# Node stages of a two-part graph network rewritten: windows of 192 edges per 128 nodes, sums with the channels on the partitions

## The diff under test

The one function for all node layers becomes `first_layer` (layer 0) and `conv_layer` (layers 1 and 2), unrolled over all halves. A tile is now 128 nodes with a window of 192 edges, loaded as 96 partitions of two edges; there are four windows a half instead of two. The operands of the sums are swapped, so that channels lie on the partitions and nodes on the columns; scales and biases per channel become per-partition operands, or rows of a product. Layer 0 makes `x` and the first `z` with one product by a combined matrix of 193 columns, and keeps `z` in SBUF (`z_res`), where the convolutions take their self-loop term from; the bias enters as a 97th row of the window. In the convolutions SyncE, not GpSimd, stores the gathered rows. The one-hots of a half are one instruction in layer 0 and four in the convolutions. Tables are read and written in pieces of one node's 384 B instead of two nodes' 768 B. In the edge stage only small set-up work changes. The second path for windows that are too small (flag 1) is left out here.

```diff
-WINDOW = 3
-WIN = WINDOW * P
+WIN = 3 * P
+SPAN = XP * XW          # 96 * 2 edges
+AHEAD = 3 * COLS
...
-def node_layer(nc, sb, sem, pair, ctx, layer, ...):
...
+def first_layer(nc, sb, sem, pair, ctx, groups, chunks, ...):
+    win = sb("win", [XP, WS, HALF, XW, R])                  # WS = 3
+    numbers = sb("numbers", [XP, HALF * XW, P])
+    y = sb("y", [C + 2, 2, COLS])
...
+        def loads(h):                                       # SyncE
+            lows = [sp.value_load(lo_i[0:1, h * HALF + u:h * HALF + u + 1], ...) for u in range(HALF)]
+            if h >= WS:
+                sp.wait_ge(summed, h - WS + 1)
+            for u, low in enumerate(lows):
+                sp.dma_start(win[:, s, u], rows[bass.ds(low, SPAN), :].rearrange("(p w) c -> p w c", w=XW)).then_inc(win_in[s], 16)
...
+            sp.dma_start(xc[0:C, x, :], a["xT"][0:C, h * COLS:(h + 1) * COLS]).then_inc(xc_in[x], 16)
+        def stores(h):                                      # SyncE: x1_tab and z_tab
...
+        def hots(h):                                        # VectorE
+            V.scalar_tensor_tensor(hot[0:XP, h % 2], wide(win[:, h % WS].rearrange("p u w c -> p (u w) c")[:, :, DST], P), float(h * COLS),
+                                   numbers[:], ALU.subtract, ALU.is_equal).then_inc(hot_set, 1)
+        def sums_and_x(h):
+            V.scalar_tensor_tensor(y[0:C + 1, h % 2], ps_a[h % 2][0:C + 1, :], msx[:, 0:1], xc[:, h % XS, :], ALU.mult, ALU.add)
+        def add_own(h):
+            V.scalar_tensor_tensor(y[0:C, h % 2], own[:, h % 2], nsc[:, 0:1], y[0:C, h % 2], ALU.mult, ALU.add)
+        def scales_of(h): # two reciprocals, two products, one scalar_tensor_tensor on 128x4
+        def high_z(h):    # two tensor_scalar of 128x96: half of z_res
+        def statistics(h): # four bn_stats of 128x96
+        def moments(h):    # four bn_aggr
...
+        def sum_edges(h):                                   # TensorE
+            for u in range(HALF):
+                for w in range(XW):
+                    last = T.matmul(ps_a[h % 2][0:C + 1, u * P:(u + 1) * P], win[:, h % WS, u, w, 0:C + 1], hot[0:XP, h % 2, u * XW + w, :],
+                                    start=(w == 0), stop=(w == XW - 1))
+        def own_features(h):
+            T.matmul(ps_h[h % 2][0:C, :], w_node[:], xc[:, h % XS, :], start=True, stop=True)
+        def products(h):
+            for u in range(HALF):
+                last = T.matmul(of_tile(h, u), y[:, h % 2, u * P:(u + 1) * P], comb[:], start=True, stop=True)
...
+def conv_layer(nc, sb, sem, pair, ctx, layer, ...):
+    GS, WS, XS, OS = 3, 3, 3, 2
+    @block.gpsimd
+    def _(pool):
+        for g in range(groups):
+            if g >= GS:
+                pool.wait_ge(rows_in[g % GS], 16 * (g // GS))
+            for u in range(2 * HALF):
+                c = g * 2 * HALF + u
+                nc.gpsimd.indirect_dma_start(g_rows[:, g % GS, u, :], None, z_of,
+                                             bass.IndirectOffsetOnAxis(ends_i[:, 0, c:c + 1], axis=0)).then_inc(gathered[g % GS], 16)
...
+        def store(g):                                       # SyncE
+            sp.wait_ge(gathered[g % GS], 16 * 2 * HALF * (g // GS + 1))
+            sp.dma_start(rows[g * 2 * COLS:(g + 1) * 2 * COLS, 0:C].rearrange("(u p) c -> p u c", p=P), g_rows[:, g % GS]).then_inc(rows_in[g % GS], 16)
...
+        def loads(h):
+            lows = [sp.value_load(lo_i[0:1, h * HALF + u:h * HALF + u + 1], ...) for u in range(HALF)]
+            if h >= WS:
+                sp.wait_ge(summed, h - WS + 1)
+            for u, low in enumerate(lows):
+                sp.dma_start(win[0:XP, s, u], rows[bass.ds(low, SPAN), :].rearrange("(p w) c -> p w c", w=XW)).then_inc(win_in[s], 16)
+            if layer == 2:
...
+                sp.dma_start(x_rows[:, x], x1_tab[h * COLS:(h + 1) * COLS, :].rearrange("(t p) c -> p t c", p=P)).then_inc(x_in[x], 16)
+
+        for g in range(groups + 1):
+            if g < groups:
+                with sp.If(flag == 0):
+                    store(g)
+                sp.wait_ge(rows_in[g % GS], 16 * (g // GS + 1))
+            if g >= 1:
+                for k in range(2):
+                    loads(2 * (g - 1) + k)
...
+        def hots(h):                                        # VectorE
+            for u in range(HALF):
+                V.scalar_tensor_tensor(hot[0:XP, h % 2, u * XW:(u + 1) * XW], wide(win[0:XP, s, u, :, DST], P), float((h * HALF + u) * P),
+                                       rowwise(iota_f[0:XP, :], XW), ALU.subtract, ALU.is_equal).then_inc(hot_set, XW)
...
+        def sum_edges(h):                                   # TensorE
+            for u in range(HALF):
+                to = ps_s[s][0:C, u * P:(u + 1) * P]
+                T.matmul(to, z_res[:, h * HALF + u, :], ident[:], start=True, stop=False)
+                T.matmul(to, win[0:C + 1, h % WS, u, 0, 0:C], hot[0:C + 1, s, u * XW, :], start=False, stop=False)
+                last = T.matmul(to, win[0:XP, h % WS, u, 1, 0:C], hot[0:XP, s, u * XW + 1, :], start=False, stop=True)
+        def next_rows(h): # layer 1: four products of the prelu's 96x128 columns with w2
+        def rows_back(h): # layer 2: eight products that turn the relu parts back to nodes on partitions
...
+        def bias_scale(h):                                  # ScalarE's queue
+            act.dma_start(hot[C:C + 1, h % 2, 0::XW, :], sq_tab[h * HALF:(h + 1) * HALF, :].unsqueeze(0)).then_inc(sq_in[h % 2], 16)
```

More of the change, by code:

```diff
@@ L348, in flag_of_tiles, with centred_weights @@
                     step(V.tensor_copy(flag_i[:], bad[0:1, 0:1]))
-                    for b in range(his):
-                        step(V.tensor_scalar(tab[:, 4, b:b + 1], part_f[:], float(WIN // 2), float(area + b * P * WIN // 2), ALU.mult, ALU.add))
+                    step(V.tensor_scalar(tab[:, 4, :], tab[:, 9, :], SPAN / P, float(area), ALU.mult, ALU.add))
                     step(V.tensor_tensor(tab[:, 5, :], tab[:, 4, :], tab[:, 3, :], ALU.subtract))
                     step(V.scalar_tensor_tensor(tab[:, 6, :], tab[:, 5, :], bad[:, 0:1], tab[:, 3, :], ALU.mult, ALU.add))
[L354 to L362, removed]
+                    step(V.tensor_copy(tab_i[:, :, 2], tab[:, 6, :]), "windows")
+                def centred_weights():
+                    dve.wait_ge(p_w1, 1)
+                    step(V.tensor_copy(ident_w1[:, C:], ps_s[0:C, 32:32 + C]))
                 def nth_of(b, i):
@@ L425, in one_block @@
                                 flag_of_tiles()
+                            elif i == 8:
+                                centred_weights()
                         else:
@@ L711, in messages @@
                         T.matmul(ps_s[:, 16:17], ones[:], bad[:, 0:1], start=True, stop=True).then_inc(p_bad, 1)
+                    if peeled(it) and it == 1 and s == 3:
+                        pe.wait_ge(steps, when["windows"])
+                        T.matmul(ps_s[0:C, 32:32 + C], centre[:], w1[:], start=True, stop=True).then_inc(p_w1, 1)
                 edge_sums(pe, messages, 1, looped=False)
@@ L793, in _ @@
                 act.wait_ge(stored, 16 * (groups + 3))
-        for layer in range(3):
+        with ExitStack() as c3:
+            z_res = c3.enter_context(nc.sbuf_tensor("z_res", [P, chunks, C], F32))
             with ExitStack() as c2:
-                node_layer(nc, maker(c2, f"l{layer}_"), *semaphores(c2, f"l{layer}_"), c2, layer, groups, chunks,
-                           a, out, rows, area, z_tab, x1_tab, bank, iota_f, part_f, ident, base, ends_i, lo_i,
-                           pool_sems.get(layer), flag_i, w_node, (w1, w2), rowp, dinv)
@@ L803, in before @@
[L803 to L810, removed]
+                first_layer(nc, maker(c2, "l0_"), *semaphores(c2, "l0_"), c2, groups, chunks, a, rows, area, z_tab[0], x1_tab, bank,
+                            iota_f, part_f, lo_i, flag_i, w_node, comb, msx, nsc, z_res, sqs, dinv)
@@ new lines, in build_program, with whole_sums @@
+            for layer in (1, 2):
+                with ExitStack() as c2:
+                    conv_layer(nc, maker(c2, f"l{layer}_"), *semaphores(c2, f"l{layer}_"), c2, layer, groups, chunks, a, out, rows, area,
+                               z_tab[layer - 1], z_tab[1] if layer == 1 else None, x1_tab, sq_tab, bank, iota_i, iota_f, part_f, ident,
+                               ends_i, lo_i, pool_sems[layer], flag_i, w2, z_res, sqs, dinv)
+def whole_sums(nc, sp, part, groups, chunks, area, rows, big, sums, pad_rows, big_in, big_acc, big_out):
+    with sp.Fori(0, chunks) as t:
+        with sp.Fori(0, groups) as k:
+            free = sp.snap(t * groups + k + 1)
+            at = sp.snap(k * (2 * COLS))
+            sp.wait_ge(big_acc, free)
+            sp.dma_start(big, rows[bass.ds(at, 2 * COLS), :].rearrange("(p u) c -> p u c", p=P)).then_inc(big_in, 16)
+        summed_all = sp.snap(t * groups + (groups + 1))
+        to = sp.snap(t * SPAN + area)
```

(240 more changed lines are left out.)

756 lines of the change are left out of this document (363 added, 393 removed).

## The computation

```python
def reference(x, src, dst, edge_attr, ...):
    # first part: one message-passing layer
    node = _mlp(x, W_node, b_node, g_node, beta_node)
    edge = _mlp(edge_attr, W_edge, b_edge, g_edge, beta_edge)
    message = _mlp(concat([x[src], x[dst], edge]), W_msg, b_msg, g_msg, beta_msg)
    x = _layernorm(x + segment_sum(message, dst, N) + node)
    # second part: two graph convolutions, self-loops added to src and dst
    dinv = rsqrt(segment_sum(1, dst, N))
    def gcn_conv(h, W, b):
        return segment_sum((h @ W)[src] * (dinv[src] * dinv[dst])[:, None], dst, N) + b
    h = prelu(gcn_conv(x, W1, b1), a)
    h = prelu(gcn_conv(h, W2, b2), a)
    return _layernorm(x + h)
```

## Baseline

| | before |
|---|---|
| time, median of 3 runs (lowest to highest) | 2754.17 us (2746.45 to 2756.67) |
| time of the profiled execution | 2749.21 us |
| its span | 2747.5 us |
| TensorE / VectorE / GpSimd / ScalarE busy | 82% / 71% / 65% / 43% |
| DMA | 424.09 MB, mean 154 GB/s |

### Profiler output for the unedited kernel

How to read it: one execution, slowest core, us unless ns; L and a number is a source line. 1 busy time by engine, 2 the same in 40 slices (tenths; PEclk the granted TensorE clock), 3 DMA queues, 4 the chain that set the end, 5 groups by cost and what they waited for, 6 DMA issues and landing times. The chain is left out here.

```text
span 2747.5 us, 62726 instructions
## 1 busy us (share of the span) xinstructions
PE 2248.8 (82%) x15214; PEld 1974.3 (72%) x15214; DVE 1938.9 (71%) x5645; ACT 1187.5 (43%) x3630; POOL 1773.0 (65%) x1780
## 2 busy tenths in 40 slices
PE   8899999999939999999936888888882777777675
PEld 4588778778728988988926878778772666666564
DVE  8546555666679999999924555555552888888886
ACT  6323223323306666766632444344440444444444
POOL 7677757773015555555548888888826888888881
PEclk9899889999969999999968989899895787777887
DMA  2357656666424444545415666666643777777774
GB/s 63 102 147 166 154 138 159 158 152 145 119 59 148 149 148 149 153 148 153 138 56 159 178 176 176 178 180 174 177 137 94 203 207 203 197 204 199 202 204 124
DMA packets 444538, 424.09 MB, mean 154 GB/s; under 512 B 105617, under 2 KB 390065, under 8 KB 444422
## 3 DMA queue, kind: packets, MB, share of 16 engines
q1 hardware_dynamic: 234292, 224.26, 28.3%
q0 software_dynamic: 51872, 101.51, 15.9%
q10 hardware_dynamic: 158258, 96.93, 12.0%
HBM read 287.05 MB, written 135.43 MB: 154 GB/s over the span
## 5 line engine op out<-in xcount | busy, mean ns | idle before, releaser
L1246 PEld LDWEIGHTS bank<-l_win,l_hot 128*128 128x128 f32 x7056 | 955.4, 215 | 73.4 <-issue 38.5
L933 POOL DMA_INDIRECT l_g_rows<-z,l_idx x784 | 844.0, 1077 | 225.9 <-issue 217.6
L1246 PE MATMUL bank<-l_win,l_hot 128*128 128x96 f32 (+1 forms) x7056 | 942.4, 297 | 0.0
L1068 DVE SCALAR_TENSOR_TENSOR l_hot<-l_win,base,l_numbers 128x768 f32<-128x768 f32 x588 | 614.3, 1046 | 311.7 <-DMA l_win<-rows 311.4
L578 POOL DMA_INDIRECT msg<-in_x,ends_i x392 | 372.1, 949 | 124.4 <-issue 119.2
L1243 PE MATMUL bank<-l_zr,ident 128*128 128x384 f32 x392 | 210.5, 625 | 262.9 <-DVE l_hot L1068 259.3
L1298 ACT ACTIVATE l_acc<-bank,dinv 128x96 f32<-128x96 f32 x784 | 202.3, 340 | 350.5 <-PE bank L1246 350.5
L960 POOL TENSOR_TENSOR l_acc<-l_acc,rowp 128x384 f32<-128x384 f32 x98 | 125.5, 1280 | 323.3 <-ACT l_acc L1285 323.3
L1320 ACT ACTIVATE l_o_rows<-l_acc,l_lift,l_inv 128x96 f32<-128x96 f32 x784 | 302.0, 458 | 59.6 <-DVE l_lift L1107 59.3
L1243 PEld LDWEIGHTS bank<-l_zr,ident 128*128 128x128 f32 x392 | 71.2, 227 | 274.9 <-DVE l_hot L1068 259.4
L388 DVE COPY g_cols<-bank 96x512 f32<-96x512 f32 x98 | 67.3, 687 | 244.7 <-PE bank L689 231.3
(11 more groups left out here) (192 smaller groups left out, 3711.5 us busy)
## 6 DMA issues: line engine op xcount, KB each, us to landing
l_win<-rows SPq DMA_DIRECT2D x588, 147.0 KB
z<-l_z_out ACTq DMA_DIRECT2D x196, 192.0 KB, 2.0
rows<-l_g_rows POOLq DMA_DIRECT2D x98, 384.0 KB
l_zr<-z SPq DMA_DIRECT2D x196, 192.0 KB
shared<-in_x SPq DMA_DIRECT2D x294, 72.0 KB
rows<-msg ACTq DMA_DIRECT2D x49, 392.0 KB
xc<-in_xT SPq DMA_DIRECT2D x98, 192.0 KB
l_xc<-in_xT SPq DMA_DIRECT2D x98, 192.0 KB, 2.9
```

Of the source, the lines that this page charges most:

```text
L933: nc.gpsimd.indirect_dma_start(g_rows[:, s, u, :], None, z_of, bass.IndirectOffsetOnAxis(idx[:, s, u:u + 1], axis=0),).then_inc(gathered[s ...
L1068: V.scalar_tensor_tensor(hot[:, s, j * WINDOW:(j + 1) * WINDOW].rearrange("p w t m -> p w (t m)"), wide(win[:, s, j, :, DST], 2 * P), base ...
L1246: last = T.matmul(ps_a[s % 2][:, u * width:(u + 1) * width], hot[:, s, u // 2 * WINDOW + w, u % 2, :], win[:, s, u // 2, w, 0:width], star ...
```

## On the chip

The kernel now needs 26.2% more time.

| | before | after |
|---|---|---|
| time, median (lowest to highest) | 2755.42 us (2746.45 to 2758.25) | 3474.40 us (3457.68 to 3500.71) |
| ratio to before, 95% interval | | 1.2625 [1.2539, 1.2711] |
| span of the profiled execution | 2747.5 us | 3476.7 us |
| layer 0: first window issued to layer 1's first gather | 802 to 1419: 617 us | 800 to 1958: 1158 us |
| layer 1: to layer 2's first gather | to 2074: 656 us | to 2665: 706 us |

The account below looks back on a forecast made before the run. SyncE was taken to bound both convolutions in GpSimd's place: 2754 + 59 + 103 - 45 = 2871 us, put at 2850 us because the landing may be shorter from SyncE's queue; range 2620 to 2930 us.

Parts of the forecast that it names:

- the term for layer 0: Layer 0: VectorE at 5.7 us a half instead of 6.15, SyncE about as much, -45 us for 98 halves.
- The rest of the sum: Both convolutions: SyncE needs 13.9 and 14.8 us a group against about 12.7, +59 and +103 us.
- the sign: Whole kernel: slower than before, 2850 us against 2754; chance of slower 0.61.
- The price of the landing: Convolutions: SyncE waits for its store's landing before loading anything, 4.68 us plus 0.45 us for the issue.
- The strongest way to the other side: Convolutions: values load faster, landings hide, gathers' 11.05 us bound both layers, 2547 us in all; chance of faster 0.33.

Follow-up runs that it names:

- the run with one instead of four: Against the kernel after, SyncE reads one window start a half in layer 0, not four, and loads all four windows from it; 3270.92 us.

## Review

### Why the prediction was wrong in size, though right in sign

The prediction was 2850 us, slower, because SyncE would take the bound of the convolutions over from GpSimd. Measured were 3474 us, 26% above before.

**The main cause of the outcome is the order of SyncE's queue in layer 0.** There SyncE issues the loads of half i and then waits for the finished rows of half i-3, which VectorE and ScalarE make only behind the one-hots of half i, whose windows have just been issued. So nothing is loaded ahead, each half pays the whole chain of about 12 us, and layer 0 went from 617 to 1158 us. SyncE stood 530 us at this wait. With nothing changed but the stores issued two halves later, it stood 13 us, layer 0 took 651 us and the kernel 2969 instead of 3474.

**The step that failed** is the term for layer 0, where 45 us were to be gained. It compared engines by the sum of their work: VectorE at some 5.7 us a half, SyncE "about as much", hence 5.7. It put SyncE's wait for finished rows at nothing, without a reason, though in the convolutions it did price SyncE's wait at its own store. A sum of work is the time of a stage only where no engine waits in its queue for a result of the work that it feeds. The loops of the kernel after show that SyncE does: the stores of half i-3 stand behind the loads of half i, and VectorE runs the one-hots of half i ahead of the scales of half i-3. The term was off by 541 + 45 = 586 us. Of these, 507 are the wait, which went with the later stores (1158 to 651 us). The other 79 are SyncE's own work, put too low: with the wait gone it is the bound, at about 6.5 us a half, not 5.7. VectorE needed less than was put, 405 us busy for 91 halves, 4.5 us each. The rest of the sum, both convolutions together, came within 30 us.

**The convolutions went as predicted, and so the sign was not luck.** SyncE stores the gathered rows, stands at its own store until it has landed, and loads eight window starts a group, about 0.65 us each. Predicted were 13.9 and 14.8 us a group and +59 and +103 us; measured were +50 us in layer 1 and +139 in layer 2, where the step from store to store took 15.6 us in the group looked at. The price of the landing was for both layers 0.45 + 4.68 = 5.13 us from the issue; measured were 4.7 us in layer 1 and 5.7 in layer 2 (medians). With layer 0's stores moved and the convolutions left as they were, the kernel took 2969 us, still slower than before. With the windows loaded one group later, so that the landing passes beside other work, the convolutions took 549 and 634 us instead of 706 and 812, less than before the change.

**The strongest way to the other side was right in kind.** It was that landings hide and the gathers bound the convolutions, for 2547 us. With both orders mended the kernel took 2641 us, 0.962 of before. In its profile, of an execution of 2604 us, layer 1 did as this way says: GpSimd waited for no landing, its gathers set the pace at 10.2 us a group (11.05 were put, for 81 us less in each layer), and the layer took 551 us where 656 - 81 = 575 had been put. The rest stayed behind. Layer 2 took 632 us (592 put), because SyncE's values and issues are slower than the gathers there, which still waited 72 us for landings. Layer 0 took 637 us (572 put), with SyncE at 6.5 us a half, so that VectorE's smaller work gains nothing.

**Transfers were not the limit of layer 0.** Two nodes' 768 B became one node's 384 B in many tables, and 102,800 of the 146,549 packets between 860 and 1940 us, in layer 0, are under 512 B. The Trainium skill, in "DMA: Bandwidth & Descriptors", Specifications, puts the least piece for line rate at 512 B. The runs here do not show that it costs layer 0 its time: with the same pieces and only the later stores, the DMA moved 139 instead of 75 GB/s in the same stretch of 320 us.

### What to carry to other kernels

Before work is summed by engine, write down for each queue, in order, what each wait hangs on; if a queue that loads waits for a result which needs what it has just loaded, its buffers, three here, are of no use. A store in a loading queue belongs so many steps back that its rows are done when the queue arrives, or on the queue of the engine that makes them. The second of these was not run here. And a wait for one's own store is best put behind other issues: 324 us here for a shift by one group.

### What the runs showed of the hardware

A value read into SyncE's registers costs about 0.67 us, one after the other, as the run with one instead of four showed (layer 0 197 us shorter for 294 values less). At four a half the values cost more than the four issues that they serve (2.77 us, against 1.88 to 2.22), and in the mended layer 0 they are the largest part of SyncE's 6.5 us. No instruction is counted busy while a value is read, so it shows in no share of busy time, only as gaps between SyncE's issues.

SyncE's wait held up the transfers behind it, while the 16 DMA engines were busy for 0.29 of the time: from 1446.35 to 1452.12 us it issued nothing. The Trainium skill, in "DMA: Bandwidth & Descriptors", Anatomy of one DMA — SWDGE (gpsimd) path, says that a semaphore wait happens on the issuing sequencer before dispatch, while the DMA engines only consume their queues; the trace agrees, for SyncE's queue.

Some of VectorE's smallest operations were slow while GpSimd computed beside them. In before's layer 0 GpSimd ran additions and products of 128x384 (281 of 530 us busy with them), and two 128x4 operations of VectorE took 443 and 502 ns on average; single ones took 0.15 or 0.74 us in the timeline. The same two lines took 159 and 166 ns in layer 2, where GpSimd only issued gathers and stores and copied indices. Not every small operation was hit: another 128x4 addition (L1080) took 161 ns in layer 0 too. The two lines in layer 0 (860 to 1390 us), and in layer 2 (busy, mean ns | idle before):

```profile
L1079 DVE TENSOR_TENSOR l_mv<-l_ln 128x4 f32<-128x4 f32 x89 | 44.7, 502 | 0.0
L1078 DVE TENSOR_TENSOR l_mv<-l_ln 128x4 f32<-128x4 f32 x89 | 39.4, 443 | 0.0
```

```profile
L1078 DVE TENSOR_TENSOR l_mv<-l_ln 128x4 f32<-128x4 f32 x98 | 16.3, 166 | 0.0
L1079 DVE TENSOR_TENSOR l_mv<-l_ln 128x4 f32<-128x4 f32 x98 | 15.6, 159 | 0.0
```

The Trainium skill, in "SBUF — State Buffer", SBUF: two separate sides, tells of a port pair that VectorE and GpSimd lock against each other for a whole instruction, among others where a VectorE operation has two SBUF inputs and the GpSimd operation reads SBUF. These rows fit it, but no run here takes GpSimd's work away alone.
